# Gated-scan and ternary-FFN block: scaled C*h, tile statistics, norms and residual order moved

## The diff under test

No operation's kind or size changes, but for twelve more small matmuls without a result that anyone reads (`keep_warm(12)`). The other edits move calls within the programs of the engines: the scaling of C*h's second half goes ahead of the last GELU step; the statistics and moments of later tiles go behind the read steps; the first norm, the roots and the residual additions change places with g_lo and the output additions; and the mean magnitudes of W1 and W2 are taken earlier in the first tile.

```diff
--- before.py
+++ after.py
@@ -372,16 +372,16 @@
             ternary(0, w1_rows, w1_tern, w1_rounded, w1_ternary)
             pool.wait_ge(bias_ready, 2)
             ternary(1, w2_rows, w2_tern, w2_rounded, w2_ternary)
-            norm_rsqrts(1, slice(0, SUBS), 12)
-            second_norm(1)
             for t in range(TILES):
                 for f in range(FB):
                     low_gelu(t, f)
-                    if f == 3 and t == 0:
-                        residuals(0)
-                    if f == 5 and t + 2 < TILES:
-                        norm_rsqrts(t + 2, slice(0, SUBS), 4 * t + 16)
+                    if t == 0 and f == 3:
+                        norm_rsqrts(1, slice(0, SUBS), 12)
+                        second_norm(1)
+                if t == 0:
+                    residuals(0)
                 if t + 2 < TILES:
+                    norm_rsqrts(t + 2, slice(0, SUBS), 4 * t + 16)
                     second_norm(t + 2)
                 if t + 1 < TILES:
                     residuals(t + 1)
@@ -423,6 +423,7 @@
             for h in range(2):
                 high_first(h, z_turned, slot[2 + h], z_hi[0], z_hi_first)
             magnitude_sums(0, w1_rows, w1_loaded)
+            magnitude_sums(1, w2_rows, w2_loaded)
             high_weights(slot[2], KB, NPROJ, 2)
 
             def gates(t):
@@ -470,7 +471,6 @@
 
             act.wait_ge(bias_summed, 1)
             gates(0)
-            magnitude_sums(1, w2_rows, w2_loaded)
             keeps(0)
             for t in range(TILES):
                 for f in range(FB):
@@ -480,22 +480,25 @@
                         act.wait_ge(g_lo_done, n)
                     nc.scalar.activation(gelu[:, f % G_BUFFERS, :], up_slot(t, f)[:], ACT.Gelu,
                                          bias=par[:, B1 + f:B1 + f + 1], scale=1.0 / ROW_SCALE).then_inc(gelu_done, 1)
-                    if f >= 1:
+                    if f == 2 and 1 <= t < TILES - 1:
+                        high_x(t + 1)
+                    if f == FB - 2:
+                        mixed(t, 1)
+                    elif f >= 1:
+                        if f == FB - 1:
+                            g_high(t, f - 2)
                         g_high(t, f - 1)
-                    if f == 5:
+                    if f == 4:
                         mixed(t, 0)
-                    if t == 0 and f == 6:
-                        high_z(1)
                 g_high(t, FB - 1)
-                mixed(t, 1)
                 if t == 0:
+                    high_z(1)
                     high_x(1)
                 if t + 1 < TILES:
                     gates(t + 1)
                     keeps(t + 1)
                 if t + 2 < TILES:
                     high_z(t + 2)
-                    high_x(t + 2)
 
         @block.tensor
         def _(pe):
@@ -549,6 +552,8 @@
             keep_warm(8)
             pe.wait_ge(par_loaded, 16 * 6)
             nc.tensor.transpose(slot[1][:, 0:NPAR], par_rows[:], ident[0:NPAR, 0:NPAR]).then_inc(par_turned, 1)
+            pe.wait_ge(rsqrts_done, 1)
+            keep_warm(12)
             for h in range(2):
                 pe.wait_ge(zn_done, HSUBS * (h + 1))
                 turn_half(h, zn, slot[2 + h], z_turned)
@@ -561,19 +566,17 @@
             turn_weights(slot[2], 1, 3)
             pe.wait_ge(gamma_ready, 1)
             pe.wait_ge(z_lo_first, 2)
+            average_magnitude(0, slot[3][:, 0:1])
             for e in range(KB):
                 project(0, slot[e], e, (1,)).then_inc(gate_summed, 1)
-            pe.wait_ge(pool_consts, 2)
-            average_magnitude(0, slot[3][:, 0:1])
+            average_magnitude(1, slot[3][:, HALF:HALF + 1])
             pe.wait_ge(proj_lo, 2 * KB)
             project(0, in_slot(0, 0), KB).then_inc(in_summed, 1)
-            pe.wait_ge(mean_floored, 1)
+            pe.wait_ge(mean_floored, 2)
             project(0, read_slot(0, 0), 2 * KB).then_inc(read_summed, 1)
             pe.wait_ge(gate_done, 2)
-            average_magnitude(1, slot[1][:, 0:1])
             pe.wait_ge(decay_done, KB)
             project(0, in_slot(0, 1), KB + 1).then_inc(in_summed, 1)
-            pe.wait_ge(mean_floored, 2)
             project(0, read_slot(0, 1), 2 * KB + 1).then_inc(read_summed, 1)
 
             def up(t, f):
@@ -853,13 +856,13 @@
             low_first(1, z_hi[0], z_lo[0], slot[3], z_hi_first, z_lo_first)
             biases(0, 0, KB)
             first_norm(0, 0, HSUBS)
+            scale(0, slot[3][:, 0:1])
+            first_norm(0, HSUBS, SUBS)
             low_weights(slot[2], KB, NPROJ, KB)
-            scale(0, slot[3][:, 0:1])
+            scale(1, slot[3][:, HALF:HALF + 1])
             place_zero(0)
             decay(0, 0)
             decay(0, 1)
-            scale(1, slot[1][:, 0:1])
-            first_norm(0, HSUBS, SUBS)
             low_x(0)
             beta_dots(KB, NPROJ)
             biases(1, KB, NPROJ)
@@ -868,39 +871,36 @@
             dve.wait_ge(bias_ready, 2)
             term(0, 0)
             term(0, 1)
-            statistics(1)
-            moments(1, 2, 2 * SUBS)
             for e in range(KB):
                 advance(0, e)
                 read(0, e)
-            first_norm(1)
+            statistics(1)
+            moments(1, 2, 2 * SUBS)
             shifts(0)
-            shifts(1)
-            statistics(2)
-            moments(2, 3, 3 * SUBS)
             for t in range(TILES):
                 if t >= 1:
                     finish(t - 1, PAIRS - 1)
                 if t + 1 < TILES:
+                    first_norm(t + 1)
+                    shifts(t + 1)
                     low_z(t + 1)
-                    low_x(t + 1)
                 if t >= 1:
                     term(t, 0)
                     advance(t, 0)
                     read(t, 0)
-                    if t + 2 < TILES:
-                        statistics(t + 2)
-                        moments(t + 2, t + 3, SUBS * (t + 3))
+                if t + 1 < TILES:
+                    low_x(t + 1)
+                if t >= 1:
                     term(t, 1)
                     advance(t, 1)
                     read(t, 1)
+                if t + 2 < TILES:
+                    statistics(t + 2)
+                    moments(t + 2, t + 3, SUBS * (t + 3))
                 if t + 1 < TILES:
                     place_zero(t + 1)
                     for e in range(KB):
                         decay(t + 1, e)
-                if t + 2 < TILES:
-                    first_norm(t + 2)
-                    shifts(t + 2)
                 for i in range(PAIRS - 1):
                     finish(t, i)
             finish(TILES - 1, PAIRS - 1)
```

## The computation

```python
def _L0_attn_ref(X, Wa, ba, Wb, bb, Wc, bc, gamma, beta, h0):
    mu = jnp.mean(X, axis=-1, keepdims=True)
    var = jnp.mean(jnp.square(X - mu), axis=-1, keepdims=True)
    Z = (X - mu) * jax.lax.rsqrt(var + LN_EPS) * gamma + beta
    A = jax.nn.sigmoid(jnp.einsum('bld,ed->ble', Z, Wa) + ba)
    P = jnp.cumprod(A, axis=1)
    Bx = jnp.einsum('bld,ed->ble', Z, Wb) + bb
    S = jnp.cumsum(Bx / (P + SCAN_EPS), axis=1)
    h = P * (h0[:, None, :] + S)
    C = jnp.einsum('bld,ed->ble', Z, Wc) + bc
    return C * h + X

def _L0_ffn_ref(x, W1, b1, W2, b2):          # W1 (1024, 256), W2 (256, 1024)
    h = jnp.einsum('bsd,fd->bsf', x, _ternary(W1)) + b1
    h = jax.nn.gelu(h, approximate=False)
    return jnp.einsum('bsf,df->bsd', h, _ternary(W2)) + b2
# _ternary(w): clip(round(w / mean|w|), -1, 1)

xn = _layernorm(X)
x = X + _L0_attn_ref(xn, ...) + _L0_ffn_ref(xn, ...)
```

## Where the time went without the edit

| | |
|---|---|
| median of 3 runs | 231.66 us (231.63 to 234.93) |
| the profiled execution | 232.92 us, span of its trace 231.1 us |
| busy, share of the span | PE 86%, DVE 62%, ACT 60%, POOL 57% |
| chain that ended last | PE 64%, DVE 14%, ACT 6%, POOL 6%, issue 5%, DMA 2% |
| granted TensorE clock, mean | 0.948 |

### Profiler output for the unedited kernel

One profiled execution on the slowest core, in us unless ns is written; L12 is line 12 of the kernel. 1 busy time (PEld: TensorE's weight loads), 2 busy tenths in 40 slices (PEclk: granted clock), 3 DMA queues, 4 the chain that ended last, 5 costly groups with the idle time before them and its releaser, 6 DMA issues.

```text
span 231.1 us, 3045 instructions
## 1 busy us (share of the span) xinstructions
PE 199.2 (86%) x1178; PEld 121.7 (53%) x1178; DVE 143.4 (62%) x215; ACT 137.9 (60%) x129; POOL 132.4 (57%) x117
## 2 busy tenths in 40 slices
PE   6589958587069997999999999999999999948994
PEld 4455422132059483444369864444798544416883
DVE  3897999999995299959919768344253162620022
ACT  2167961458980199867597945666975366481000
POOL 1582728999989980287299803773950046755000
PEclk9889995999859999999999999999999999995899
DMA  6789596400136804900080158001702300000014
GB/s 206 230 296 262 169 171 195 87 0 0 31 64 122 151 3 154 209 1 3 19 162 0 48 161 157 3 0 37 144 3 75 106 3 0 0 0 0 3 45 136
DMA packets 44197, 19.99 MB, mean 86 GB/s; under 512 B 33796, under 2 KB 43928, under 8 KB 44184
## 3 DMA queue, kind: packets, MB, share of 16 engines
q1 hardware_dynamic: 43728, 19.40, 34.0%
q10 hardware_dynamic: 456, 0.40, 0.6%
HBM read 7.22 MB, written 4.19 MB: 49 GB/s over the span
## 4 chain that ended last, share of the span: by engine, by line
PE 64%; DVE 14%; ACT 6%; POOL 6%; issue 5%; DMA 2%; ACTq 0%; SPq 0%; DVEq 0%; POOLq 0%
PE slot L533 23%; PE slot L615 22%; PE slot L600 14%; PE slot L610 4%; DVE bn L688 3%; POOL zn L323 2%; DVE xn L712 2%; DMA rows<-in_L_attn_X_dram 2%; POOL rsqrts L310 2%; POOL g_lo L364 2%; ACT gelu L481 2%; ACT g_hi L464 2%; DVE halves L692 1%; DVE state L820 1%; DVE halves L694 1%
## 5 line engine op out<-in xcount | busy, mean ns | idle before, releaser
L364 POOL TENSOR_TENSOR g_lo<-gelu,g_hi 128x1024 f16<-128x1024 f32 x32 | 67.6, 2131 | 58.9 <-ACT g_hi L464 58.9
L481 ACT ACTIVATE gelu<-slot,par 128x1024 f32<-128x1024 f32 x32 | 35.5, 1113 | 44.3 <-PE slot L600 42.9
L600 PE MATMUL slot<-x_hi,w1T 128*128 128x512 f16 x128 | 39.5, 391 | 10.2 <-DVE state L810 3.9
L600 PE MATMUL slot<-x_lo,w1T 128*128 128x512 f16 x128 | 39.4, 391 | 0.0
L464 ACT CAST g_hi<-gelu 128x1024 f16<-128x1024 f32 x32 | 32.8, 1040 | 0.0
L615 PE MATMUL slot<-w2T,g_hi 128*128 128x256 f16 x256 | 31.8, 287 | 0.0
L835 DVE TENSOR_TENSOR rows<-slot,rows 128x512 f32<-128x512 f32 x16 | 10.8, 689 | 32.9 <-PE slot L615 32.9
L615 PEld LDWEIGHTS slot<-w2T,g_hi 128*128 128x128 f16 x256 | 26.5, 103 | 4.1
L615 PE MATMUL slot<-w2T,g_lo 128*128 128x256 f16 x256 | 28.6, 273 | 0.0
L615 PEld LDWEIGHTS slot<-w2T,g_lo 128*128 128x128 f16 x256 | 25.0, 98 | 3.1
L600 PEld LDWEIGHTS slot<-x_hi,w1T 128*128 128x128 f16 x128 | 12.3, 100 | 27.1 <-issue 7.9
(11 more groups left out here) (83 smaller groups left out, 250.8 us busy)
## 6 DMA issues: line engine op xcount, KB each, us to landing
out_dram<-rows SPq DMA_DIRECT2D x16, 256.0 KB, 2.1
rows<-in_L_attn_X_dram SPq DMA_DIRECT2D x3, 1024.0 KB, 6.2
rows<-in_L_attn_X_dram SPq DMA_DIRECT2D x4, 256.0 KB, 4.3
g_hi<-in_L_ffn_W_dram SPq DMA_DIRECT2D x1, 1024.0 KB, 5.7
gate<-in_L_ffn_W_dram SPq DMA_DIRECT2D x1, 1024.0 KB, 5.1
gelu<-in_L_attn_Wa_dram ACTq DMA_DIRECT2D x1, 256.0 KB, 3.8
gelu<-in_L_attn_Wb_dram SPq DMA_DIRECT2D x1, 256.0 KB, 6.0
gelu<-in_L_attn_Wc_dram SPq DMA_DIRECT2D x1, 256.0 KB, 6.1
```

Source lines behind the costliest of these rows:

```text
L364: nc.gpsimd.tensor_tensor(g_lo[:, f, :], gelu[:, f % G_BUFFERS, :], g_hi[:, f, :], ALU.subtract).then_inc(g_lo_done, 1)
L481: nc.scalar.activation(gelu[:, f % G_BUFFERS, :], up_slot(t, f)[:], ACT.Gelu, bias=par[:, B1 + f:B1 + f + 1], scale=1.0 / ROW_SCALE).then_ ...
L600: mm = nc.tensor.matmul(dst[:, c], w1T[:, f, k, :], xs[:, half_subs(half), k, :], start=(k == 0 and n == 0), stop=(k == KB - 1 and n == 1))
```

## Measured

The edit saved 4.3% of the run time.

The kernel after takes 222.96 us (222.2 to 223.4, 4 runs), the kernel before, beside it, 232.3 us (231.63 to 234.93, 4 runs): ratio 0.9574, 95% interval 0.949 to 0.9659 (the quotient of the two medians alone is 0.9598). The span of the profiled execution fell from 231.1 to 221.6 us, by 9.5 us.

The account below looks back on a forecast made before the run. From the first tile's end TensorE's pace was taken to bound the kernel; 231.66 us less 6.3 for the tail and 8.0 for the first tile gave 217.4, rounded to 217 us, between 211 and 224.

Parts of the forecast that it names:

- The forecast for the tail: Last tile, behind the last up step: scaling ahead of the last GELU step shortens TensorE's wait and keeps its clock, -6.3 us.
- both of its parts: Tail: some 3.7 us of TensorE's 4.35 us wait given back, and some 3 us of slow matmuls behind it.
- the second part: Tail, transposes and first high block behind TensorE's last wait: a clock that holds gives back some 3 us.
- The 0.5 us that the forecast took off: Tail: about 0.5 us subtracted from the gain, as the last g_hi now come a little later.
- The step that failed: First tile: tile 1's gates start 8 us earlier; slow clock takes back about 2.5, wait and statistics give 1.56 and about 1; -8 us.
- The sum: Whole kernel: 231.66 - 6.3 (tail) - 8.0 (first tile) = 217.4 us, with no change in the tiles between.
- The slow clock in the gates: Tile 1's gate projections: after TensorE stands idle some 6 us, a slow clock takes back about 2.5 us.
- The strongest way to the other side: zn of tile 1 behind four g_lo: GpSimd and VectorE block each other, gates 20 us later, about 237 us; slower 0.03.

## Looking back

### Why the prediction was right in direction and range, and which term it missed

**The main cause of the gain is the scaling of C*h ahead of the last GELU step.** In the last tile it shortened the stretch from the first up step to the end from 48.11 to 41.35 us, 6.76 of the 9.5 us by which the span fell. With only this move undone, the new kernel took 228.97 us instead of 222.96; with only this move made, the old one took 228.01 us, where it took 232.88 beside it. The forecast for the tail was 6.3 us, and it held with both of its parts. TensorE's last wait went from 4.35 to 0.51 us, and the first block of the down product behind it from 5.74 to 3.66 us. That the second part is the clock was shown by small matmuls put into the old kernel's last wait: the wait for the scaling stayed, the block fell to 3.66 us, and the last tile was 2.9 us shorter. The 0.5 us that the forecast took off, as the last g_hi come later, did not show.

**The step that failed is the first tile: 8 us were forecast there, and 2.7 us came** (1.91 us ahead of tile 1, 0.82 us in it; two executions with the old code up to the tail differed by 1.4 us ahead of tile 1). The forecast put the end of zn (GpSimd's second norm, for tile 1) at 58 us, the low part made from it at 62 and tile 1's gate projections ("the gates") at 67.5; the kernel had them at 63.66, 67.93 and 72.58 us, each 5 to 6 us late. The sum had no term for one edit: four norms of xn on VectorE now stand ahead of the low weights, right behind the W1 scale that sends GpSimd into its rounding of W1. Three of the four then lasted 2.06 to 2.07 us instead of 0.40, each until the GpSimd instruction beside it (1.89 to 2.05 us) had ended. The low weights came 6.5 us late (25.90 instead of 19.41 us), some 5 us of it by these norms, and TensorE stood idle 5.30 us ahead of the first scan projection. With W1's scale put behind these norms, and nothing else changed, no norm took more than 0.65 us, the gates started at 67.61 us, and the kernel took 218.24 us. With the norms put back behind the decay scans, where the old kernel had them, it took 219.04 us. So this overlap costs about 4 to 5 us. With it gone, the rest of the forecast for the first tile comes out as a sum: the gates begin at 67.61 us, and tile 1 at 81.98 us, 7.5 us earlier than in the old kernel. The forecast's range reached to 224 us, so it held the result with 1 us to spare and with this term missing.

The Trainium skill, page "SBUF — State Buffer", section "Who interferes with whom", says that VectorE's two-port modes, which a tensor-scalar operation can enter, and GpSimd need the same pair of ports, and that the one that comes first holds it for its whole instruction. The trace agrees: beside an idle GpSimd such a norm takes 0.40 us, beside the rounding it takes as long as one rounding instruction.

**The slow clock in the gates was foreseen at 2.5 us, and cost 2.8 us**: behind an idle time of 4.82 us TensorE came back at half its clock, 1.2 GHz (granted 0.50 from 72.6 to 77.6 us), and the gates took 7.99 us instead of 5.19. With the scaling put back to its old place TensorE reached the gates straight from the high blocks (the down product with the g_hi), and the granted clock was 1.00 there.

**The strongest way to the other side was named with the right two engines but at the wrong place**: the forecast feared that GpSimd and VectorE would hold each other up around zn of tile 1, by 20 us. They did so some 40 us earlier, at the norms of tile 0, and by 5 us. Behind zn of tile 1 GpSimd got slower too: four g_lo took 12.49 us, where four behind zn took 8.48 in the old kernel. But they ended at 76.12 us, and TensorE came to the products with the g_lo only at 80.40 us, so that neither the gates nor these products waited for them. What stretched these g_lo was not tried.

What stays open is the share of each smaller move in the 2.7 us of the first tiles (the roots and zn behind four g_lo, the statistics behind the read steps, the averages earlier, the twelve more small matmuls). None of these was tried by itself.

### What to carry to other kernels

When calls are moved between two places of one engine's program, look at what the other engines run at the new place, not only at whether the inputs are there. Here four short norms beside GpSimd's rounding took 6.35 us instead of 1.35: a scale that starts a long GpSimd job belongs behind the short VectorE operations that would be caught by it. The wait at the end of this TensorE-bound kernel cost twice, 3.8 us as the wait and 2.9 us in the clock behind it, so the last producer ahead of such a wait should go before any work that can follow it. A move made for the last tile acts in every tile; in the first it opened a pause of 4.82 us, behind which the gates ran 2.8 us longer at the lower clock.

### What the runs showed of the hardware that was not expected

The collision is not only in the norms. With GpSimd busy rounding W2, the first state scan of the kernel after took 3.77 us where the kernel before, with GpSimd at the small roots beside it, had 2.35 us, and the last rounding of W2 took 3.75 us where the one of W1 took 1.90. The timelines of VectorE and GpSimd:

```profile
38.54 1.89 POOL L353 TENSOR_SCALAR gate<-gate 128x2048 f32<-128x2048 f32 x1
...
38.81 3.77 DVE L823 TENSOR_TENSOR_SCAN state<-gate,state_scaled,state 128x1024 f32<-128x1024 f32 x1
...
40.52 3.75 POOL L356 TENSOR_SCALAR g_lo<-gate 128x2048 f16<-128x2048 f32 x1
```

By these rows they stretch each other in turn: the scan begins while the rounding before runs, and the next rounding begins while the scan runs. The decay scan, of the same size, reads one of its two inputs from PSUM (`slot`), and it does nothing of the kind. In the kernel before two of them ran beside the rounding of W1 in 4.46 us, and the rounding kept its 1.90 us:

```profile
21.85 4.46 DVE L800 TENSOR_TENSOR_SCAN keep<-gate,slot 128x1024 f32<-128x1024 f32 x2
...
25.89 1.90 POOL L356 TENSOR_SCALAR g_lo<-g_hi 128x2048 f16<-128x2048 f32 x1
```

The Trainium skill, page "SBUF — State Buffer", section "Who interferes with whom", says that a VectorE instruction with two inputs in SBUF contends with a GpSimd instruction that reads SBUF. The first tile's state scan reads two tiles there (`gate` and `state`), and these rows agree. With W1's scale put behind the norms the scan still took 3.76 us, so this second overlap is still there to be removed; that was not tried.
